# A two-layer projection block: order of the tiles, unrolled loops, four product banks, and one cast moved to ScalarE

### What is the reference?

```python
xn = _layernorm(x)
# layer 0: differential attention, 32 heads of 16, 8 key/value heads
qp, kp, v = xn @ wq.T, xn @ wk.T, xn @ wv.T      # qp: 1024 columns, kp: 256, v: 128
q1, k1 = _apply_rope(q1, cos, sin), _apply_rope(k1, cos, sin)
q2, k2 = _apply_rope(q2, cos, sin), _apply_rope(k2, cos, sin)
# layer 1: attention (16 heads of 32) and a gated MLP
x1 = _rmsnorm(xn, ln1_w)
q, k, v = x1 @ Wq.T, x1 @ Wk.T, x1 @ Wv.T        # no rotary step here
h = _rmsnorm(xn, ln2_w)                           # goes to the MLP
```

### Which lines change?

The four blocks are written out instead of a hardware loop of three and a last one, and the empty instructions behind the waits are gone. Within a block the two value units of layer 0 come first, rotary and plain tiles follow in an interleaved order, and the value units of layer 1 stay last. The product has four banks instead of two. The cast of the rotary sum to its high part is ScalarE's instead of VectorE's. `q_raw` and `q_parts` keep two buffers each. The work on the next block's norms is placed between other units than before.

```diff
-UNITS = TILES + 2 * V_UNITS
-L0_FIRST, L0_V, L1_FIRST, L1_V = 0, L0_TILES, L0_TILES + V_UNITS, L0_TILES + V_UNITS + L1_TILES
+ROPE, PLAIN, VAL0, VAL1 = "rope", "plain", "val0", "val1"
+UNIT_ORDER = ((VAL0, 0), (VAL0, 1), (ROPE, 0), (ROPE, 1), (ROPE, 2), (PLAIN, 0), (ROPE, 3), (ROPE, 4), (PLAIN, 1),
+              (ROPE, 5), (ROPE, 6), (PLAIN, 2), (ROPE, 7), (ROPE, 8), (PLAIN, 3), (ROPE, 9), (PLAIN, 4), (PLAIN, 5),
+              (PLAIN, 6), (PLAIN, 7), (VAL1, 0), (VAL1, 1))
+UNITS = len(UNIT_ORDER)
+AT = {unit: n for n, unit in enumerate(UNIT_ORDER)}
+TILE_ORDER = tuple(unit for unit in UNIT_ORDER if unit[0] in (ROPE, PLAIN))
+TILE_AT = {unit: n for n, unit in enumerate(TILE_ORDER)}
...
+PJ = 4
...
-        pj = psum("pj", [P, 2, CH])
+        pj = psum("pj", [P, PJ, CH])
...
+            def tile_store(ch, unit):
+                kind, t = unit
+                b, col, slot = ch // 2, (ch % 2) * CH, tile_no(ch, unit) % 2
+                if kind == ROPE:
+                    sp.wait_ge(rope_lo, rope_no(ch, t) + 1)
+                    s, m = (t // (NQ0 // 2), t % (NQ0 // 2)) if t < NQ0 else (t - NQ0, 0)
+                    dst, rows = (scr["q0"], NH0 * D0) if t < NQ0 else (scr["k0"], NKV * D0)
+                    dst = dst[b * rows + m * P:b * rows + (m + 1) * P, s, :, col:col + CH]
+                else:
+                    sp.wait_ge(plain_lo, ch * L1_TILES + t + 1)
+                    dst, m = (scr["q1"] if t < L1_TILES // 2 else scr["k1"]), t % (L1_TILES // 2)
+                    dst = dst[b * H + m * P:b * H + (m + 1) * P, :, col:col + CH]
                 sp.dma_start(dst, f32(parts[:, slot])).then_inc(q_stored[slot], 16)
...
+            residual_store(0)
+            for ch in range(NCH):
+                for unit in UNIT_ORDER:
+                    if unit == (VAL0, 0) and ch + 1 < NCH:
+                        x_load(ch + 1)
+                    if unit in ((VAL0, 0), (VAL0, 1), (ROPE, 0), (ROPE, 1)):
+                        h_store(ch, AT[unit])
+                    if unit in TILE_AT:
+                        tile_store(ch, unit)
+                    if unit == (PLAIN, 4) and ch + 1 < NCH:
                         residual_store(ch + 1)
...
+            def bank_of(ch, unit):
+                u = unit_no(ch, unit)
+                if u >= PJ:
+                    pe.wait_ge(proj_read, u - PJ + 1)
+                return u % PJ
...
+            for ch in range(NCH):
+                for unit in UNIT_ORDER:
+                    if unit == (VAL0, 0):
+                        pe.wait_ge(split_done, first_job(ch, False) + XN_JOBS)
+                    if unit == (PLAIN, 0):
+                        pe.wait_ge(split_done, first_job(ch, True) + XS_JOBS)
+                    if unit[0] in (ROPE, PLAIN):
+                        features(ch, unit)
+                    else:
+                        values(ch, unit)
+                    if unit == (VAL0, 0):
                         turn(ch, True)
+                    if unit == (ROPE, 9) and ch + 1 < NCH:
                         turn(ch + 1, False)
...
-            def read_tile(ch, u, q):
-                act.wait_ge(proj_done, ch * UNITS + u + 1)
-                act.nop(nofuse=True)
-                act.wait_ge(q_taken, ch * TILES + q + 1)
-                act.nop(nofuse=True)
-                nc.scalar.copy(qs[:, q % 2], pj[:, u % 2]).then_inc(proj_read, 1)
...
+            def read_tile(ch, unit):
+                u, q = unit_no(ch, unit), tile_no(ch, unit)
+                act.wait_ge(proj_done, u + 1)
+                if q >= 2:
+                    act.wait_ge(q_taken, q - 1)
+                nc.scalar.copy(qs[:, q % 2], pj[:, u % PJ]).then_inc(proj_read, 1)
+            def rope_high(ch, t):
+                r, q = rope_no(ch, t), tile_no(ch, (ROPE, t))
+                act.wait_ge(rope_sum, r + 1)
+                if q >= 2:
+                    act.wait_ge(q_stored[q % 2], 16 * (q // 2))
+                nc.scalar.copy(parts[:, q % 2, HI], qc[:, r % 3]).then_inc(rope_hi, 1)
...
+            for ch in range(NCH):
+                more = ch + 1 < NCH
+                for unit in UNIT_ORDER:
+                    if unit in TILE_AT:
+                        read_tile(ch, unit)
+                        n = TILE_AT[unit]
+                        if n and TILE_ORDER[n - 1][0] == ROPE:
+                            rope_high(ch, TILE_ORDER[n - 1][1])
+                    else:
+                        read_values(ch, unit)
+                    if unit in ((VAL0, 0), (VAL0, 1), (ROPE, 0), (ROPE, 1)):
+                        for n in range(2):
+                            read_turned(ch, True, 2 * AT[unit] + n)
+                    if not more:
+                        continue
+                    if unit == (ROPE, 5):
+                        layer_root(ch + 1)
+                    if unit == (ROPE, 8):
+                        squares(ch + 1)
+                    if unit == (ROPE, 9):
+                        rms_root(ch + 1)
+                    if unit[0] == PLAIN and 4 <= unit[1] < 4 + XN_JOBS:
+                        read_turned(ch + 1, False, unit[1] - 4)
+                    if unit == (VAL1, 0):
+                        rms_scale(ch + 1)
...
-            def rope_high(ch, t):
-                s = t % 2
-                dve.wait_ge(rope_sum, ch * L0_TILES + t + 1)
-                dve.nop(nofuse=True)
-                dve.wait_ge(q_stored[s], 16 * (ch * (TILES // 2) + t // 2 + 1))
-                dve.nop(nofuse=True)
-                nc.vector.tensor_copy(parts[:, s, HI], qc[:, t % 3]).then_inc(rope_hi, 1)
...
+            def plain(ch, t):
+                q, n = tile_no(ch, (PLAIN, t)), ch * L1_TILES + t + 1
+                dve.wait_ge(proj_read, unit_no(ch, (PLAIN, t)) + 1)
+                if q >= 2:
+                    dve.wait_ge(q_stored[q % 2], 16 * (q // 2))
+                nc.vector.tensor_copy(parts[:, q % 2, HI], qs[:, q % 2]).then_inc(plain_hi, 1)
                 dve.wait_ge(plain_hi, n)
-                dve.nop(nofuse=True)
-                nc.vector.tensor_tensor(parts[:, s, LO], qs[:, s], f32(parts[:, s, HI]), ALU.subtract).then_inc(plain_lo, 1)
+                nc.vector.tensor_tensor(parts[:, q % 2, LO], qs[:, q % 2], f32(parts[:, q % 2, HI]), ALU.subtract).then_inc(plain_lo, 1)
                 dve.wait_ge(plain_lo, n)
                 dve.sem_inc(q_taken, 1)
...
+            for ch in range(NCH):
+                more = ch + 1 < NCH
+                for unit in UNIT_ORDER:
+                    if unit[0] == ROPE:
+                        rope_start(ch, unit[1])
+                    n = TILE_AT.get(unit, 0)
+                    if n and TILE_ORDER[n - 1][0] == ROPE:
+                        rope_add(ch, TILE_ORDER[n - 1][1])
+                    if unit[0] == PLAIN:
+                        plain(ch, unit[1])
+                    if unit in ((VAL0, 0), (VAL0, 1), (ROPE, 0), (ROPE, 1)):
+                        for n in range(2):
+                            split_low(ch, True, 2 * AT[unit] + n)
+                    if not more:
+                        continue
+                    if unit == (ROPE, 5):
+                        layer_stats(ch + 1)
+                    if unit == (ROPE, 7):
+                        layer_norm(ch + 1)
+                    if unit == (ROPE, 9):
+                        rms_stats(ch + 1)
+                    if unit[0] == PLAIN and 4 <= unit[1] < 4 + XN_JOBS:
+                        split_low(ch + 1, False, unit[1] - 4)
+                    if unit == (PLAIN, 5):
+                        rms_norm(ch + 1)
...
             def rope_low(ch, t):
-                s = t % 2
-                pool.wait_ge(rope_hi, ch * L0_TILES + t + 1)
-                pool.nop(nofuse=True)
-                nc.gpsimd.tensor_tensor(parts[:, s, LO], qc[:, t % 3], f32(parts[:, s, HI]), ALU.subtract).then_inc(rope_lo, 1)
+                r, q = rope_no(ch, t), tile_no(ch, (ROPE, t))
+                pool.wait_ge(rope_hi, r + 1)
+                nc.gpsimd.tensor_tensor(parts[:, q % 2, LO], qc[:, r % 3], f32(parts[:, q % 2, HI]), ALU.subtract).then_inc(rope_lo, 1)
+            residual(0)
+            for ch in range(NCH):
                 for t in range(L0_TILES):
                     rope_sin(ch, t)
                     if t:
                         rope_low(ch, t - 1)
+                    if t == L0_TILES - 1:
+                        rope_low(ch, t)
+                        if ch + 1 < NCH:
+                            residual(ch + 1)
```

More of the change, by code:

```diff
@@ L272, in operand_tile, with unit_no, tile_no, rope_no @@
                     else (ht[:, n // 2 % 2, HI], ht[:, n // 2 % 2, LO]))
+        def unit_no(ch, unit):
+            return ch * UNITS + AT[unit]
+        def tile_no(ch, unit):
+            return ch * TILES + TILE_AT[unit]
+        def rope_no(ch, t):
+            return ch * L0_TILES + t
         @block.sync
@@ L291, in chunk @@
[L291 to L306, removed]
-                        residual_store(ch + 1)
```

(153 more changed lines are left out.)

70 lines of the change are left out of this document (9 added, 61 removed).

### What did one profiled run look like?

How to read it: one execution, slowest core, us unless ns; L and a number is a source line. 1 busy time by engine, 2 the same in 40 slices (tenths; PEclk the granted TensorE clock), 3 DMA queues, 4 the chain that set the end, 5 groups by cost and what they waited for, 6 DMA issues and landing times. The chain is left out here.

```text
span 2360.9 us, 42742 instructions
## 1 busy us (share of the span) xinstructions
PE 2170.0 (92%) x16776; PEld 1449.5 (61%) x16776; DVE 1497.4 (63%) x1933; ACT 1048.4 (44%) x1900; POOL 255.2 (11%) x217
## 2 busy tenths in 40 slices
PE   3798796999999999999999999999976999999999
PEld 3677674655555555555555555555565888888887
DVE  4877874677777777777777766666235444334443
ACT  3343341266666666666666665556611111111010
POOL 1533531000000000000000000000000111111111
PEclk9898897599999999999999999999987999999999
DMA  5344436333333333332223454350082000000001
GB/s 181 143 158 163 151 152 171 42 47 47 47 47 47 47 45 47 45 44 44 44 42 45 81 112 96 84 115 9 11 341 65 27 28 20 7 27 27 27 1 71
DMA packets 96872, 173.81 MB, mean 74 GB/s; under 512 B 31706, under 2 KB 44634, under 8 KB 95722
## 3 DMA queue, kind: packets, MB, share of 16 engines
q1 hardware_dynamic: 96708, 171.50, 29.9%
HBM read 108.47 MB, written 61.15 MB: 72 GB/s over the span
## 5 line engine op out<-in xcount | busy, mean ns | idle before, releaser
L1152 ACT ACTIVATE att_probs<-att_scores_t 128x512 f32<-128x512 f32 x1440 | 786.2, 601 | 465.6 <-PE att_scores_t L1061 345.4
L998 PE MATMUL att_scores<-att_k_stack,att_q_stack 48*128 48x512 f32 (+5 forms) x1920 | 705.2, 420 | 44.2 <-DVE att_neg_tops L1193 19.8
L1048 PE MATMUL att_scores_t<-att_q_stack,att_k_stack 50*128 50x512 f32 (+5 forms) x1920 | 719.2, 423 | 10.3 <-ACT att_probs L1152 10.2
L1190 DVE TENSOR_REDUCE att_neg_tops<-att_scores 128x2 f32<-128x1024 f32 x480 | 564.7, 1220 | 103.8 <-PE att_scores L998 59.3
L1048 PEld LDWEIGHTS att_scores_t<-att_q_stack,att_k_stack 50*128 50x128 f32 (+1 forms) x1920 | 349.2, 188 | 254.9 <-ACT att_probs L1152 173.1
L1193 DVE TENSOR_REDUCE att_neg_tops<-att_scores 128x8 f32<-128x1024 f32 x240 | 293.9, 1224 | 195.1 <-PE att_scores L1011 189.3
L998 PEld LDWEIGHTS att_scores<-att_k_stack,att_q_stack 48*128 48x128 f32 (+1 forms) x1920 | 354.3, 192 | 101.7 <-DVE att_neg_tops L1190 41.2
L1099 PE MATMUL att_out<-att_probs,att_v_stack 128*32 128x512 f32 (+3 forms) x3840 | 385.5, 497 | 0.0
L1658 PE MATMUL ps_gate_up<-ht_all,win 128*128 128x512 f32 x1536 | 365.3, 390 | 16.0 <-DVE win L1734 16.0
L1011 PE MATMUL att_scores<-att_masks 64*128 64x128 bf16 (+1 forms) x2304 | 352.9, 226 | 0.0
L1061 PE MATMUL att_scores_t<-att_masks 64*128 64x128 bf16 (+1 forms) x2304 | 347.0, 225 | 0.0
(11 more groups left out here) (131 smaller groups left out, 1756.8 us busy)
## 6 DMA issues: line engine op xcount, KB each, us to landing
q_parts<-q_parts SPq DMA_DIRECT2D x48, 512.0 KB, 2.7
att_q_stack<-q_parts SPq DMA_DIRECT2D x192, 128.0 KB
k_parts<-q_parts SPq DMA_DIRECT2D x24, 512.0 KB, 3.0
att_k_stack<-k_parts SPq DMA_DIRECT2D x192, 64.0 KB
att_q_stack<-q_parts SPq DMA_DIRECT2D x24, 512.0 KB
att_k_stack<-k_parts SPq DMA_DIRECT2D x24, 512.0 KB
h_parts<-ht SPq DMA_DIRECT2D x16, 512.0 KB, 3.3
ht_all<-h_parts SPq DMA_DIRECT2D x2, 4096.0 KB, 24.1
```

The costliest lines, as they stand in the source:

```text
L998: mm = nc.tensor.matmul(ps_s[:, bank_s + j, to:to + width], q, k, start=True, stop=diagonal is None)
L1048: mm = nc.tensor.matmul(ps_t[:, n % BANKS, to:to + width], k, q, start=True, stop=diagonal is None)
L1152: nc.scalar.activation(probs[:, (NS * g + s) % PROBS, map_of(g, s, e)], ps_t[:, n % BANKS], ACT.Exp, scale=layer_of(g).scale).then_inc(exp ...
L1190: nc.vector.tensor_reduce(tops[:, par, maps, to], ps_s[:, bank:bank + 2], AX.X, ALU.max, negate=True).then_inc(freed, 1)
```

### How long did it take before?

| quantity | value |
|---|---|
| median of 3 runs | 2363.57 us (2359.61 to 2364.66) |
| the profiled execution's own time | 2362.7 us |
| its span | 2360.9 us |
| busy in the span: TensorE, VectorE, ScalarE, GpSimd | 2170.0, 1497.4, 1048.4, 255.2 us |
| stretch 24 to 394 us (the projection): TensorE, VectorE, ScalarE, GpSimd busy | 291.93, 276.15, 133.71, 145.90 us of 370 |
| granted clock of TensorE in that stretch | 0.92 |
| first rotary product of the second block, of the third | 143.36 us, 227.41 us |
| last value copy of the projection begins | 392.82 us |
| first matmul of the attention behind it | 406.67 us |

### Faster or slower?

Change in run time: +1.7%.

| | median | runs |
|---|---|---|
| before | 2364.11 us | 2359.61 to 2366.0 |
| changed | 2403.7 us | 2401.16 to 2408.97 |

The ratio is 1.0173, with a 95% interval of 1.0149 to 1.0197. The change made the program 40 us slower. The profiled execution took 2408.97 us (its span is 2406.3), 5 us above the median.

The account below looks back on a forecast made before the run. TensorE's waits for VectorE's rotary queue were taken to bound the old kernel; the new q_parts ring makes blocks 94 to 98 us, and block changes plus tail lose 30 to 50 us: 2403 us, range 2372 to 2432.

Parts of the forecast that it names:

- ring: Projection, through two q_parts buffers: two rotary and one plain tile take 13.9 us, about 14.7 with hand-overs; TensorE needs 8.7.
- sine product: Ring step for the next rotary tile, before GpSimd forms the earlier rotary tile's low part: 1.3 us.
- hand-overs: Passing work between engines within the ring: lifts its sum from 13.9 to about 14.7 us.
- the store: Ring step, counted twice: from the end of a low part until its q_parts buffer is free, 3.4 us.
- three pure rings for each block: Middle of a projection block: three rings of 14.7 us each.
- The total of a block: One projection block of 512 tokens: 94 to 98 us, against 84.05 before.
- the first plain tile: Opening of a block, up to its first plain tile: about 18 us.
- last rotary and four plain tiles: Late part of a block, with the residual store in the tiles' queue: some 22 us.
- values and transposes: End of a block, where they wait for the last split: 10 to 14 us.
- block changes: Three steps from one projection block to the next: each loses 10 to 14 us.
- the tail: Last projection block's longer end: a few us more lost.
- The other side: Stores and GpSimd's steps hide behind other tiles: block 70 to 73 us, program about 2315 us; chance of faster 0.12.

### Why was the prediction right?

The change was forecast to cost 30 to 50 us, and it cost 40. The time before was 2364.11 us, the time after 2403.7, and 2403 was forecast. The mechanism was right. That the number came out within 1 us is luck, as the terms below show.

**The main cause.** The new order puts a plain tile (layer 1) behind every two rotary tiles (layer 0), and all tiles share two store buffers (`q_parts`). This closes a ring that takes longer than the matmuls of its three tiles. The plain tile waits until the first rotary tile of its group is stored. That tile's high part waits until the last rotary tile of the group before is stored. And that one's low part stands on GpSimd behind the sine product of the next rotary tile, which VectorE starts only after the plain tile between them. The ring was measured at 13.2 us in the last block, where TensorE needs 8.7 for three tiles. With four store buffers in place of two, and nothing else of the order changed, the kernel took 2350.56 us: the 40 us went, and 13 more. With the interleave alone undone and all the rest of the change kept (two store buffers, four product banks, the cast on ScalarE, the blocks written out), it took 2359.6 us. With only GpSimd's low parts moved ahead of the next sine product, it took 2375.45 us. In the old order a third buffer brought nothing (2360.48 beside 2362.66 us), so it is the order and the buffers together.

**What bounded the kernel before** fits its trace: a block of 84.05 us against 67 of TensorE's own work, with 8.74 us of wait in one piece that VectorE ended; no run tested this by itself. Taking the cast from VectorE did lower its load, from 276.15 to 230.72 us, and it made up little of the loss, because VectorE then waited: before the plain casts 71.9 us for stores, against 11.8 before.

**The ring's terms.** The prediction summed 13.9 us, 14.7 with hand-overs, and the pure ring took 13.2. The term that was mis-sized most is the store: 3.4 us, taken from a gap in the looped kernel, against 2.8 measured after the change between the end of a low part and the next cast into its buffer (406.16 to 408.95). It stands in the sum twice. The transfer itself was no faster. The pages of both kernels have the same line for these stores (count, size, median us from issue to landing):

```profile
q_parts<-q_parts SPq DMA_DIRECT2D x48, 512.0 KB, 2.7
```

So the 0.6 us lie in what stands around the transfer, the waits and hand-overs; that it is the loop of the kernel before, whose waits carry an empty instruction behind each, was not tested. Two smaller terms were off as well: the sine product took 1.64 us where 1.3 was put, and the hand-overs came to about 0.35 us where 0.8 was allowed.

By the Trainium skill's page "DMA: Bandwidth & Descriptors", section "Anatomy of one DMA — SWDGE (gpsimd) path", a transfer takes about 2.0 us plus its bytes over 436 thousand. For 512 KB that makes an estimate of 3.2 us. The page's fit is for transfers issued from GpSimd; these stores are issued from SyncE, and the 2.7 us measured here counts.

**Blocks with norm work.** The sum took three pure rings for each block. In the blocks that also prepare the next one, the plain casts came 14.3, 13.8 and 14.3 us apart (177.37, 191.69, 205.44, 219.69 us). In the second and third of these, ScalarE's cast ended its wait with VectorE's sum, not with a store: the statistics and the norm of the next block had pushed the sum back. So the forecast of 14.7 us for a ring was close for those steps because another chain there is as long, which is luck. The total of a block was right: 94 to 98 us forecast, 96.4 and 94.7 measured. Its parts were too: 18 us forecast to the first plain tile and 17.3 measured (161.23 to 178.52), 22 forecast for the last rotary and four plain tiles and 23.6 measured, 10 to 14 forecast for values and transposes and 12.9 measured (244.41 to 257.27).

**Where the time went, block by block.** The forecast took 10 to 14 us for each of three block changes and a few more for the tail. From one block's first product on TensorE to the next, the profiled executions lost 8.0, 12.4 and 9.2 us, and 10.6 from the last block's first product to the attention; the first block began 3.3 us earlier (before: 56.33, 143.36, 227.41, 312.95 and 406.67 us; after: 53.00, 148.04, 244.47, 339.21 and 443.54). That makes 36.9 us. Two steps fell below the forecast and the tail came out above it, so errors cancelled.

**Four banks and the cast.** That banks can't make up for a slower rate was confirmed: with two the kernel took 2399.3 us, no slower than with four. The cast on ScalarE was worth about 8 us in the new order (2411.64 us with it back on VectorE), less than the loss and of the other sign.

**The other side** that the prediction named, stores and GpSimd's steps hidden behind other tiles' work, with a block of 70 to 73 us and a time near 2315 us, was not reached even with four store buffers: blocks stayed at 84 us. There TensorE still waited 4.3 us for the splits of the normed operand, 2.9 us for the next norm and 4.9 to 6.4 us for the first values' operand. That the new places of the norm and of the values have a cost of their own, which two buffers had hidden, is argued from these waits and not tested. Nor was the writing-out of the loop undone by itself; together with all else but the interleave it cost nothing (2359.6 beside 2363.91 us).

### What carries over to other kernels?

When work of two kinds is interleaved through a shared pair of buffers, follow one buffer round: who frees it, and what stands ahead of that step in its engine's program order. An order in which a later tile's step must come before an earlier tile's last step makes a ring across groups. Here four product banks instead of two did not help against it; two more store buffers did, and moving that one step ahead gave back 28 of 40 us. Relieving an engine that is busy 276 of 370 us is worth little (here about 8 us) if the new order makes it wait instead.

### What did the runs show that was not expected?

**The attention slowed down too, in this execution.** From its first matmul to the end it took 1954.2 us before (406.67 to 2360.9) and 1962.8 us after (443.54 to 2406.3), though none of its code changed. The windows of both at the same distance from its first matmul (length us, busy us of each engine, granted clock, share of DMA, GB/s):

```profile
446.67:466.67 20.00, 20.00 (x179) 15.20 (x179) 10.56 (x10) 9.89 (x18) 0.00 (x0) 0.54 0.01 2
466.67:486.67 20.00, 19.85 (x217) 10.29 (x219) 16.67 (x21) 14.49 (x28) 0.00 (x0) 1.00 0.26 43
```

```profile
483.54:503.54 20.00, 20.00 (x167) 15.08 (x165) 10.55 (x9) 9.29 (x17) 0.00 (x0) 0.50 0.01 2
503.54:523.54 20.00, 20.00 (x157) 9.50 (x157) 13.04 (x17) 11.32 (x22) 0.00 (x0) 0.73 0.05 12
```

Before, the granted clock was back at its upper level (1.00, 2.4 GHz) in the fourth stretch of 20 us; after, it was at the lower level (0.50, 1.2 GHz) for all of the third and a part of the fourth, with TensorE busy for 20.00 of 20 us in the third stretch of both. It did 157 matmuls in the fourth stretch after and 217 before. This part is 8.5 us of the 45.4 us between the two profiled spans. The other kernels had 1954.0 us (four buffers), 1955.7 (two banks), 1956.2 (tiles apart), 1957.4 (low parts early) and 1954.6 (cast back) for the same part, so it is not a cost of the new order as such. How much of it the median of 2403.7 holds can't be told exactly. The two fastest executions of the changed kernel took 2401.16 and 2401.44 us, at a mean granted clock of 0.958 and 0.956, beside 2408.97 us and 0.952 in the profiled one; they are 37 us above the kernel before, which is what the projection alone lost. The page "TensorE: Matmul & The Clock Gate" of the Trainium skill, section "What's actually happening", says that the throttled clock is the default and that activity releases it; the rows agree, as both kernels come out of the idle time at 0.50 and rise later under the same work. What set the moment of the rise was not shown.

**The norm as a limit.** With rotary and plain tiles apart and four banks, TensorE waited 13.73 us in one piece for the next block's norm, though VectorE had worked through the rotary tiles without a wait for a store. Running ahead moved the wait to another place rather than removing it.
